# First layer of a four-layer kernel: tail jobs placed in the last group's chunks, and two of each group's four gate products placed behind the first chunk's turning

**Trace summary.** How to read it: one execution, slowest core, us unless ns; L and a number is a source line. 1 busy time by engine, 2 the same in 40 slices (tenths; PEclk the granted TensorE clock), 3 DMA queues, 4 the chain that set the end, 5 groups by cost and what they waited for, 6 DMA issues and landing times. The chain is left out here.

```text
span 1519.1 us, 21861 instructions
## 1 busy us (share of the span) xinstructions
PE 1294.1 (85%) x7443; PEld 807.4 (53%) x7443; DVE 883.7 (58%) x1723; ACT 567.7 (37%) x957; POOL 351.5 (23%) x344
## 2 busy tenths in 40 slices
PE   5667988998998677799999998999765989989996
PEld 3434645654664455466666644454443556544564
DVE  5756566656656675343314369889777352556334
ACT  2473475547547451122321241443322312233310
POOL 3177031121302413510221002221037000000143
PEclk9779999999999878899999999999858899999998
DMA  9142123122211312300000060000002100111223
GB/s 359 54 126 85 43 61 100 50 53 78 78 33 50 101 63 102 95 1 1 0 0 0 15 234 0 1 0 1 1 24 88 32 25 28 42 43 56 61 65 90
DMA packets 72082, 88.87 MB, mean 59 GB/s; under 512 B 19174, under 2 KB 55334, under 8 KB 71337
## 3 DMA queue, kind: packets, MB, share of 16 engines
q1 hardware_dynamic: 65836, 70.78, 15.2%
q0 software_dynamic: 6144, 16.79, 3.4%
HBM read 61.14 MB, written 26.38 MB: 58 GB/s over the span
## 5 line engine op out<-in xcount | busy, mean ns | idle before, releaser
L413 PE MATMUL l_banks<-l_xnT,all_region_a 128*128 128x512 f32 x288 | 134.4, 614 | 4.6 <-ACTq L802 3.8
L2009 PE MATMUL l_banks<-l_xnT,mid_region_c 128*128 128x512 f32 (+1 forms) x192 | 89.5, 616 | 10.8 <-DVE l_xnT L2225 10.8
L962 POOL TENSOR_TENSOR all_region_b<-all_region_b,l_lc 128x512 f32<-128x512 f32 x64 | 89.4, 1418 | 30.9 <-DMA all_region_b<-l_lc_rows 30.9
L413 PEld LDWEIGHTS l_banks<-l_xnT,all_region_a 128*128 128x128 f32 x288 | 55.1, 197 | 65.2 <-issue 56.3
L791 ACT ACTIVATE all_region_b<-all_region_b 128x512 f32<-128x512 f32 x64 | 69.5, 1086 | 20.0 <-PE l_banks L413 10.4
L1192 DVE SCALAR_TENSOR_TENSOR l_xbc<-l_pre,all_cols,l_xbc 128x512 f32<-128x512 f32 x72 | 61.7, 857 | 19.2 <-ACT l_xbc L724 14.2
L413 PE MATMUL l_banks<-all_region_a,all_xa 128*128 x234 | 66.7, 402 | 7.0 <-DVE all_x L1033 5.4
L954 POOL TENSOR_TENSOR l_yr<-l_yr,all_neg_half 128x1 f32<-128x1 f32 x16 | 11.2, 697 | 236.2 <-DVE l_yr L1055 236.2
L2009 PEld LDWEIGHTS l_banks<-l_xnT,mid_region_c 128*128 128x128 f32 (+1 forms) x192 | 35.2, 188 | 57.2 <-issue 45.3
L2892 POOL TENSOR_TENSOR l_rstd<-l_moments,all_neg_half 128x4 f32<-128x4 f32 x12 | 12.4, 1032 | 218.8 <-DVE l_moments L2952 218.3
L1249 DVE TENSOR_TENSOR all_region_b<-all_region_b,l_cbd 128x512 f32<-128x512 f32 x64 | 56.3, 880 | 10.9 <-ACT all_region_b L791 7.2
(11 more groups left out here) (475 smaller groups left out, 2841.2 us busy)
## 6 DMA issues: line engine op xcount, KB each, us to landing
all_region_b<-l_lc_rows SPq DMA_DIRECT2D x256, 64.0 KB
all_xa<-slots_in SPq DMA_DIRECT2D x39, 128.0 KB, 2.1
slots_out<-all_xa SPq DMA_DIRECT2D x39, 128.0 KB, 2.1
mid_vector_rows<-slots_in SPq DMA_DIRECT2D x39, 128.0 KB, 2.2
slots_out<-all_region_a SPq DMA_DIRECT2D x39, 128.0 KB, 1.7
slots_in<-l_xp SPq DMA_DIRECT2D x4, 1024.0 KB, 12.8
all_region_a<-l_gate_up SPq DMA_DIRECT2D x1, 4096.0 KB, 16.0
all_x<-x SPq DMA_DIRECT2D x4, 512.0 KB, 5.6
```

The source lines that it names most:

```text
L413: return nc.tensor.matmul(out, lhsT, rhs, start=start, stop=stop, **kw)
L962: nc.gpsimd.tensor_tensor(bc[:, k, :, :], bc[:, k, :, :], spread(lc[:, c, heads], 1, BLK), ALU.subtract).then_inc(dd_ready.sem, 1)
L2009: return nc.tensor.matmul(out, lhsT, rhs, start=start, stop=stop)
```

**Timings so far.**

| | before |
|---|---|
| median of 3 runs | 1523.3 us (1521.97 to 1527.78) |
| profiled execution | 1520.9 us, span 1519.1 us |
| granted TensorE clock, mean | 0.933 of full speed |
| TensorE busy | 1294.1 us (85%) |
| VectorE busy | 883.7 us (58%) |
| ScalarE busy | 567.7 us (37%) |
| GpSimd busy | 351.5 us (23%) |

**Computes.**

```python
def _ssm(x, W_in, conv_w, dt_bias, A_log, D, norm_w, W_out):   # first layer, mixer
    zxbcdt = x @ W_in.T                                        # z, xBC, dt
    xBC = _causal_conv_silu(xBC, conv_w)
    ...
    Lmat = jnp.exp(jnp.where(tril, diff, -jnp.inf))            # decay between two tokens of a chunk
    CB = jnp.einsum('bcihn,bcjhn->bcijh', Cc, Bc)
    M = CB * Lmat * dtc[:, :, None, :, :]
    Yd = jnp.einsum('bcijh,bcjhp->bcihp', M, xs_c)             # "near" and "far" in the kernel
    states = jnp.einsum('bcqh,bcqhn,bcqhp->bchpn', wdec, Bc, xs_c)
    ...
    return yn @ W_out.T
...
shared = _silu_and_mul(x @ w_sh_gate_up) @ w_sh_down           # gate, up, down
return (routed + shared).reshape(orig_shape)
...
q, k, v = jnp.split(qkv, 3, axis=-1)                           # second layer: w_qkv, w_out
scores = jnp.einsum('bqh,bkh->bqk', q, k) / scaling
...
scale = jnp.maximum(jnp.mean(jnp.abs(w)), EPS)                 # second layer: w1, w2 to -1, 0, 1
w_ternary = jnp.clip(jnp.round(w / scale), -1.0, 1.0)
```

**Change tried.** At each group's start only two of the four gate products stand ahead of the first chunk's turning; the other two follow it, ahead of the products with the weighed rows. ScalarE applies SiLU to the convolution's first two blocks ahead of the gates, makes the first piece's decay ahead of `place`, and the last two gates behind it. VectorE weighs the first piece's decays (`near`) ahead of `weigh`. In the last group `w1` is loaded in the first chunk instead of behind the last `up` product, the two magnitudes are taken within the third chunk instead of behind the second, and the folds, the measuring and normalising for the next layer, and the rounding of `w2` are moved forward; the three last steps on VectorE stand in another order.

```diff
--- before.py
+++ after.py
@@ -242,6 +242,7 @@
         order += take_round((ins[1:] if g > 0 else []) + [("gate", g, u) for u in range(SHARED)])
         order += [(("out", g - 1, NCH - 1), 7)] if g > 0 else []
         order += [(("tok", g, 0), 3), (("bc", g, 0), 7)]
+        late_gates = SHARED // 2
         for c in range(NCH):
             order += [(("state", g, c), 1), (("far", g, c), 1), (("near", g, c), 0), (("y", g, c), 2)]
             if (g % HALVES, c) != (HALVES - 1, NCH - 1):
@@ -265,7 +266,7 @@
                     order += [(("xT", g + 1, 0), 4), (("xT", g + 1, 1), 4)]
             if (g, c) == (GROUPS - 1, 2):
                 order.append(("weight_mean", 4))
-    order += [("w_qk", 4), ("w_vo", 1), (("out", GROUPS - 1, NCH - 1), 7), ("qv_bias", 4)]
+    order += [("w_qk", 5), ("w_vo", 6), (("out", GROUPS - 1, NCH - 1), 7), ("qv_bias", 4)]
     jobs = Jobs(mem, banks, 1, order)
 
     mem.filled_base[0] -= GROUPS * NCH
@@ -402,10 +403,11 @@
                         tile_step(f)
                     if c + 2 < NCH:
                         decay_rows(g, c + 2, k)
+                if (g, c) == (GROUPS - 1, 0):
+                    jobs.wait_filled(sp, 0, ("in", GROUPS - 1, CONV_BLK + Z_BLK - 1))
+                    sp.dma_start(l1.w1, io["w1T"].rearrange("(k p) n -> p k n", p=P)).then_inc(l1.w1_sem, 16)
         jobs.wait_filled(sp, 0, ("gu", MOE_TILES - 1))
         sp.dma_start(l1.w2, io["w2T"].rearrange("(k p) n -> p k n", p=P)).then_inc(l1.sem, 16)
-        jobs.wait_filled(sp, 0, ("up", GROUPS - 1, SHARED - 1))
-        sp.dma_start(l1.w1, io["w1T"].rearrange("(k p) n -> p k n", p=P)).then_inc(l1.sem, 16)
 
     @block.tensor
     def _(pe):
@@ -662,17 +664,24 @@
                     if j == 2:
                         out_proj(g - 1, NCH - 1)
             pe.wait_ge(w.ffn_sem, 16 * 2)
-            for u in range(SHARED):
+            for u in range(SHARED - late_gates):
                 half_unit(g, "gate", u)
             pe.wait_ge(xbc_ready.sem, xbc_ready.done(g))
             by_tokens(g, 0)
             b_and_cb(g, 0)
+            for u in range(SHARED - late_gates, SHARED):
+                half_unit(g, "gate", u)
             for c in range(NCH):
                 from_before(g, c)
                 for k in range(PIECES):
                     if k == 1:
                         skipped(g, c)
                     near(g, c, k)
+                    if (g, c, k) == (GROUPS - 1, NCH - 1, 0):
+                        pe.wait_ge(l1.fold_sem, 16 * 2)
+                        fold("w_qk", 0, l1.qkv[:, DK:2 * DK, :])
+                    if (g, c, k) == (GROUPS - 1, NCH - 1, 2):
+                        fold("w_vo", 2 * DK, l1.out)
                     if k == 1 and c + 1 < NCH:
                         by_tokens(g, c + 1)
                     tiles = steps_at.get((g, c, k), [])
@@ -701,11 +710,8 @@
                     jobs.wait_room(pe, 0, "weight_mean")
                     jobs.fill(mm(jobs.bank("weight_mean")[:, 0:2], ones[:, :], wabs[:, :]), "weight_mean")
                 assemble(g, c)
-        pe.wait_ge(l1.fold_sem, 16 * 2)
-        fold("w_qk", 0, l1.qkv[:, DK:2 * DK, :])
-        fold("w_vo", 2 * DK, l1.out)
+        fold_biases()
         out_proj(GROUPS - 1, NCH - 1)
-        fold_biases()
 
     @block.scalar
     def _(act):
@@ -814,6 +820,11 @@
                 nc.scalar.activation(xgT[f % 2].rearrange("p k t -> p (k t)"), jobs.bank(("tx", f))[:, 0:DIM],
                                      ACT.Copy).then_inc(xgT_ready.sem, 1)
                 jobs.free(act.drain(), ("tx", f))
+
+        def magnitude(i, part):
+
+            nc.scalar.activation(below, part.rearrange("p a n -> p (a n)"), ACT.Abs, accum_out=wabs[:, i:i + 1])
+            act.drain()
 
         def square(g, c):
 
@@ -848,18 +859,22 @@
             if g > 0:
                 for j in range(1, CONV_BLK + Z_BLK):
                     in_proj(g, j)
-            for u in range(SHARED):
+            conv_silu(g, 0)
+            conv_silu(g, 1)
+            for u in range(SHARED - late_gates):
                 gate(g, u)
-                if u < SHARED - 1:
-                    conv_silu(g, 2 * u)
-                    conv_silu(g, 2 * u + 1)
+                conv_silu(g, 2 * u + 2)
+                conv_silu(g, 2 * u + 3)
             skips(g)
             if g == 0:
                 act.wait_ge(tables_free.sem, 1)
+            exps(g, 0, 0)
             if g == 0:
                 act.wait_ge(cleared, 16 * CLEARS)
             place(g, 0)
-            for k in range(PIECES):
+            for u in range(SHARED - late_gates, SHARED):
+                gate(g, u)
+            for k in range(1, PIECES):
                 exps(g, 0, k)
             for c in range(NCH):
 
@@ -870,6 +885,13 @@
                         turned("xT", g + 1, xnT)
                     if c + 1 < NCH:
                         exps(g, c + 1, k)
+                    if (g, c, k) == (GROUPS - 1, 2, 0):
+                        act.wait_ge(l1.w1_sem, 16)
+                        magnitude(0, l1.w1)
+                    if (g, c, k) == (GROUPS - 1, 2, 1):
+                        act.wait_ge(l1.sem, 16)
+                        magnitude(1, l1.w2)
+                        act.drain().then_inc(weight_sum, 1)
                 act.wait_ge(strip_done.sem, strip_done.done(g, (c + 1) * PIECES - 1))
                 if (g, c) != (0, 0):
                     n = g * NCH + c - 1
@@ -883,13 +905,6 @@
                     place(g, c + 1)
                     exps(g, c + 1, PIECES - 1)
                     square(g, c)
-                if (g, c) == (GROUPS - 1, 1):
-                    act.wait_ge(l1.sem, 16 * 2)
-                    for i, part in enumerate((l1.w1, l1.w2)):
-                        last = nc.scalar.activation(below, part.rearrange("p a n -> p (a n)"), ACT.Abs,
-                                                    accum_out=wabs[:, i:i + 1])
-                        act.drain()
-                    act.drain().then_inc(weight_sum, 1)
         square(GROUPS - 1, NCH - 1)
 
     @block.gpsimd
@@ -1016,10 +1031,10 @@
                     out_scale(g, c - 1)
                 for t in behind:
                     scatter(t)
-            if g == GROUPS - 1:
-                pool.wait_ge(moments_ready.sem, moments_ready.done(1, 0))
-                nc.gpsimd.tensor_tensor(rstd[:, 0:GT], moments[:, 0:GT, 1], mem.neg_half[:, 0:GT], ALU.pow).then_inc(
-                    rstd_ready.sem, 1)
+                if (g, c) == (GROUPS - 1, 2):
+                    pool.wait_ge(moments_ready.sem, moments_ready.done(1, 0))
+                    nc.gpsimd.tensor_tensor(rstd[:, 0:GT], moments[:, 0:GT, 1], mem.neg_half[:, 0:GT], ALU.pow).then_inc(
+                        rstd_ready.sem, 1)
             out_scale(g, NCH - 1)
 
     @block.vector
@@ -1400,12 +1415,12 @@
             dve.wait_ge(xbc_ready.sem, xbc_ready.done(g))
             take_xs(g, 0)
             take_cb(g, 0)
+            near(g, 0, 0)
             weigh(g, 0)
             dve.wait_ge(decay_ready.sem, decay_ready.done(g, 0))
             for c in range(NCH):
                 if c == 0:
                     from_state(g, c)
-                    near(g, c, 0)
                 else:
                     take_y(g, c - 1)
                     from_state(g, c)
@@ -1442,16 +1457,18 @@
                     normalise(g + 1, xn).then_inc(xn_ready.sem, 1)
                 if c > 0:
                     out_stats(g, c - 1)
+                if (g, c) == (GROUPS - 1, 1):
+                    measure(0)
                 if (g, c) == (GROUPS - 1, 2):
-                    measure(0)
                     thresholds()
                     quantise(0)
+                if (g, c) == (GROUPS - 1, NCH - 1):
+                    normalise(0, xn, 1)
             take_y(g, NCH - 1)
             out_add(g, NCH - 2)
-        normalise(0, xn, 1)
+        quantise(1)
+        out_stats(GROUPS - 1, NCH - 1)
         take_folds()
-        out_stats(GROUPS - 1, NCH - 1)
-        quantise(1)
         out_add(GROUPS - 1, NCH - 1)
         take_biases()
         dve.drain()
@@ -3398,7 +3415,7 @@
     l1.w1 = mem.region_a[:, 0:DK * FFN_BLK * P].rearrange("p (a b) -> p a b", a=DK)
     at = DK * (D_IN + N_EXP)
     l1.w2 = mem.region_a[:, at:at + FFN_BLK * DIM].rearrange("p (a b) -> p a b", a=FFN_BLK)
-    l1.sem, l1.fold_sem = sem("w_l1"), sem("w_l1_fold")
+    l1.sem, l1.w1_sem, l1.fold_sem = sem("w_l1"), sem("w_l1_first"), sem("w_l1_fold")
     l1.w_qk, l1.w_vo = mem.xa[:, 3 * GT:3 * GT + DK, :], mem.xa[:, 3 * GT + DK:3 * GT + 2 * DK, :]
     w.in_sem, w.gate_sem, w.ffn_sem, w.out_sem = sem("w_in"), sem("w_gate"), sem("w_ffn"), sem("w_out")
     w.moe_sem = sem("w_moe")
```

**After the run.** The edit cost 0.61% of the run time.

The changed kernel takes 1532.55 us (median of 11 runs, 1529.01 to 1540.44) against 1523.32 us before (median of 11, 1518.23 to 1527.78). The ratio is 1.0061, with a 95% interval of 1.0041 to 1.0082: 0.6% slower. Its profiled execution took 1529.14 us, with a span of 1527.4 us and a mean granted clock of 0.932 (before: 1519.1 us and 0.933).

A forecast was written before the change was run, and what follows sets the result against it. ScalarE was taken to set the pace at group starts, with waits to recover in the tail. Tail -9, three group starts +4.5 and first group -1 sum to -5.5 us, thus 1517.5 us, range 1509 to 1525.

The forecast's parts named there:

- ScalarE, not TensorE, sets when a group's first chunk gets going: Group starts: TensorE waits for ScalarE, which works without a pause from 474.26 to 492.33 us.
- Two gates fill the 3.6 us in which TensorE waits for the weighed rows: Group starts: two gates, 8 matmuls of 0.44 us, fill TensorE's 3.6 us idle time before the weighed rows.
- Two loads less one pause, +1.5 us a group, +4.5 us in all: Three group starts with expert tiles: two more table loads add 2.56 us, a removed ScalarE pause gives back about 1.1.
- The first group, -1 us: Start of the first group, which has no expert tile in its first chunk: counted at -1 us.
- The tail, -9 us: Last group's end: earlier w1 load, moved folds, earlier rounding of w2 and returning clock together give about -9 us.
- its four terms: Tail: third chunk's assembly with w1 earlier -6 us, folds +2.6, rounding of w2 -3.3, clock 2 us back.
- the two folds at +2.6 us: Tail: folds of 3.62 us move into the last chunk, where waits hide about 1 us: +2.6 us.
- the clock at -2: Tail: TensorE's clock, at half speed in parts of these chunks, may return 2 us as waits vanish.
- The end: Tail, last output product: rounding of w2 starts before that product is ready, -3.3 us.
- The strongest way to the other side, 1529 us: Loads delay all four groups by 2.56 us (+10), tail gains only 4; slower by over 0.5% had chance 0.09.

The follow-up runs named there:

- changed, second profile: The changed kernel measured again with no edit, in a later session: 1535.58 us against 1530.42 for the kernel before, ratio 1.0027.

**Why the prediction was wrong.**

The prediction was 1517.5 us, a gain of 0.4%, in a range of 1509 to 1525 us. The measured median was 1532.55 us against 1523.32 us, a ratio of 1.0061 (1.0041 to 1.0082). The main cause is the order at the starts of the groups, the four blocks of 512 tokens that the first layer works through. There the change puts an Exp between SiLUs, so ScalarE loads two more tables (1.28 us each) inside work that has no gap and that TensorE's first `up` product of the group waits for. In the profiled pair this made the way to that product 4.8 us longer over three groups; TensorE's longer wait then put slow clock behind it, for another 5.3 us. With this part of the change alone the kernel took 0.56% more than before (0.26 to 0.86%). With the whole change, but the two late gates computed by Tanh, which needs no other table than Exp, it took 0.32% less than before (0.03 to 0.62%).

I had added up -5.5 us; the first layer came out at +7.8 us in the profiled pair. Of the 13.3 us between them, 5.3 us are the clock behind the `up` products, which my sum left out, 4.2 us the tail's gain, which I put too high, and 4.8 us lie in the middle of the groups, mostly slow clock, which no run here ties to the change. The rest, -1.0 us, is the loads and the first group.

Point by point:

- *ScalarE, not TensorE, sets when a group's first chunk gets going.* Right, and closer than I had expected. Time from a group's end to its first `up` product, for the three groups with expert tiles there, and from that product to the first copy of the near products:

| kernel | to the first `up` | from there to the copy |
|---|---|---|
| before | 42.62, 42.61, 42.60 | 16.29, 13.12, 10.04 |
| tail's part alone | 42.61, 42.61, 42.61 | 16.29, 13.11, 10.03 |
| changed, first profile | 44.21, 44.19, 44.20 | 17.36, 15.71, 11.71 |
| changed, second profile | 44.19, 44.21, 44.20 | 18.45, 13.00, 12.74 |
| group starts' part alone | 44.18, 44.21, 44.20 | 18.50, 14.51, 12.52 |
| changed, VectorE's weighing put back | 44.23, 44.21, 44.22 | 18.54, 14.84, 11.62 |
| changed, late gates by Tanh | 41.70, 41.69, 41.72 | 16.20, 12.91, 10.02 |
| late gates, all decays behind them | 43.87, 43.86, 43.88 | 16.26, 13.09, 10.04 |

- *Two gates fill the 3.6 us in which TensorE waits for the weighed rows.* They didn't. In the last group TensorE waited 3.63 us there and 1.15 us at the `up` product; with the change it waits 2.01 us ahead of the first chunk's turning (for the SiLU of the convolution's blocks), 2.45 us for the weighed rows and 3.81 us at the `up` product. This alone cost nothing, since ScalarE is last.

- *Two loads less one pause, +1.5 us a group, +4.5 us in all.* The first column confirms it: +1.6 us a group, +4.8 us in all, and -0.9 us a group without the loads. The Trainium skill, ScalarE: Activation LUTs, section Table sets: the hidden batching unit, advises to batch activations by table set and lists tanh in the set of exp. The Tanh kernel agrees: its Exp and its late gates share one load. The same page, section What ACT_TABLE_LOAD costs, gives about 2.66 us for each switch, 1283 ns for the load and 1380 ns for a drain. Here the measurement decides: the load took 1.28 us, the SiLU began 1.30 us after the load's start, and the two loads together cost 2.5 us (44.20 less 41.70, with and without them).

- *Nothing said on what the longer wait at the `up` product does to the clock.* This is the step that failed. I counted the clock only as a gain in the tail and put it at nothing at the group starts. TensorE had also waited 3.6 us at each group start before, and parts of its work there ran at half clock (0.92 to 0.96 granted over the stretch), but that lay ahead of the point where ScalarE is last and cost nothing: the way to the `up` product took 42.60 to 42.62 us at either share. With the change the wait, 3.81 to 4.68 us, stands directly ahead of the `up` product, and what follows ran at 0.90, 0.81 and 0.85 of full clock, 1.2 GHz in part: the `up` product took 3.02 to 3.78 us instead of 1.98. The second column prices it: +1.1, +2.6 and +1.7 us, +5.3 us in all, as much again as the loads. The four profiles with the two more loads have this in 11 of 12 group starts. In the twelfth (13.00 us) the clock had already fallen before that wait: from 361.90 to 365.31 us it was granted at 0.50, and the products with the weighed rows took longer; TensorE then waited only 2.33 us, and the `up` product ran at full clock. So a slow patch ahead of the wait is free, and one behind it is paid. The four profiles without the loads have slow clock behind the `up` product in none of 12. The Trainium skill, TensorE: Matmul & The Clock Gate, section HAM oscillation — how this bites in real kernels, describes the like for waits on transfers: waits between bursts of matmuls bring the slow clock back, and the next burst pays. The traces agree, with 3.02 to 3.78 us for an `up` product that took 1.98 at full clock.

- *The first group, -1 us.* Its end came 2.3 us earlier in the profile after, but 4.2 us later (182.32 us) in the changed kernel's second profile. In the eight profiles it lies between 174.1 and 186.2 us, so no effect of the change can be read from it.

- *The tail, -9 us* (its four terms add to -8.7). The sign was right, the size in the profiled pair was half: -4.8 us. Counted from the copy of the near products before it, the product with `zs` that ends the last group's third chunk came 4.1 us sooner, not 6, since the third chunk's assembly came 2 us later than I placed it. From there to the last such product I had the two folds at +2.6 us and the clock at -2, thus +0.6; it took 1.5 us more. The end gained 2.2 us (I said 3.3). With the tail's part of the change alone, where no group start was disturbed, these three came to -4.7, +0.1 and -2.2 us: the tail took 6.8 us less than before and the kernel 0.57% less (0.24 to 0.90%). The clock did return, from 0.83 granted over the tail to 0.88 with the change and 0.91 with its part alone, but what it gave and what the folds took can't be read apart.

- *The strongest way to the other side, 1529 us.* It named the right place, and came near the measured time by luck. It charged the loads at 2.56 us in four groups (+10 us) and left 4 us of the tail's gain. The tail's -4.8 us is close to that; but the loads cost 1.6 us a group, in three groups, and the clock behind the `up` products, 5.3 us that it had not in it, made up the difference.

What stays open. The 4.8 us in the middle of groups lie between the first chunk and the group's end of the second and third groups. TensorE's waits there are the same as before; single stretches ran at half clock, such as an output product of 3.44 us instead of 1.97. The kernels with the tail's part alone or with Tanh show such patches there too, so I tie them to no edit. The size of the whole also moved: 1.0061 (1.0041 to 1.0082) in one comparison, 1.0027 (0.9999 to 1.0055) in the other, while the two parts multiply to 0.9999. Whether the parts simply add isn't shown. In the five profiles of kernels with the tail's part and late gates the last group's fourth chunk ran at a granted clock of 0.83 to 0.91 and took 19.3 to 20.9 us from copy to copy; in the one profile with the tail's part alone it ran at 1.00 and took 17.95. And with late gates, but all decays behind them, the group starts cost 3.8 us in the profile, 0.25%, yet the kernel took 0.22% more than before (-0.04 to 0.47%) and kept nothing of the tail's 0.57%. The cost of the group starts and the gain of the tail are each shown; by how much the one outweighs the other is not settled beyond these intervals.

**What to carry to other kernels.**

Before you fill an engine's idle time, ask which engine ends the wait behind it: TensorE's 3.6 us at a group start were free, because ScalarE was last 7 us further on. To fill them, the change added 1.6 us to ScalarE's chain. Moving an activation across others is priced by the tables in between, and on an engine without gaps every load counts in full (2.5 us for two loads of 1.28). A wait that moves from ahead of hidden work to ahead of work that the rest waits for can bring the slow clock with it: here that doubled the price (5.3 us on top of 4.8).

**What was unexpected of the hardware.**

How exactly a chain repeats: the time from a group's end to the first `up` product agreed within 0.05 us among groups and among kernels with the same order on ScalarE, whatever clock TensorE was granted on the way: 42.60 to 42.62 us at 0.92 to 0.96 with the order of before, 44.18 to 44.23 us at 0.94 to 1.00 with that of the change. And how much the early part scatters: the first group ended at 174.1 to 186.2 us in eight profiles.
